# Target one-hots of the weighted sweeps moved from VectorE to ScalarE

## The chip, the cores and the metric

The kernel runs on one core of one Trainium2 chip. The metric is the device time of one execution in microseconds (us), as the median of three runs.

## The reference, cut to what matters

The reference is four graph layers in a row over 12,500 nodes of 32 features and 400,000 edges. Layers 0 and 3 are the ones that the change touches. For each edge a small network makes 256 path weights from the edge's features, the source node's row is multiplied with them and with the edge's four harmonics, and the message is added to the target node:

```python
h = jax.nn.relu(edge_feat @ W1 + b1)                 # layer 3: two silu layers of 64
w = (h @ W2 + b2).reshape(e, 4, MUL, MUL)
s_e, v_e = s[src], v[src]
m0 = ALPHA * (einsum('ei,eio->eo', s_e * sh0, w_000) + C110 * einsum('eim,em,eio->eo', v_e, sh1, w_110))
m1 = ALPHA * (einsum('ei,em,eio->eom', s_e, sh1, w_011) + einsum('eim,eio->eom', v_e * sh0, w_101))
out = segment_sum(concat(m0, m1), dst, num_segments=n)
```

Layers 1 and 2 (a coupled product and two graph convolutions) lie between them and are not touched. Edges come sorted by target.

## The kernel before, in words

Everything happens in `build`: a setup, `weighted_edges` for layer 0 ("first weighted sweep"), `coupled_edges`, two convolutions, and `weighted_edges` again for layer 3 ("second weighted sweep"), each followed by a phase over the nodes.

A weighted sweep walks over 628 blocks of 640 edges (5 tiles of 128 edges, an edge on a partition), four blocks a turn, in four ring slots. The edges of one block hit targets that lie close together, so each block sums its messages into a window of 64 nodes that starts at the block's lowest target. A pass over all blocks adds one window; the loop over passes runs as often as the widest block needs, and here the 628 blocks are walked once a sweep (3140 gathers of one tile each).

For each block:

- SyncE loads the block's source numbers and harmonics (`fill`, L546 and L547) once the message four blocks before is finished, and the edge features (`feed`, L551).
- GpSimd issues five indirect DMAs (L587), one for each tile, that gather the source rows. Before every second block it waits until TensorE has finished the weights two blocks before (`w_ready`).
- TensorE makes the hidden layer (`hidden_mm`: L603, and in the second sweep also L605), the path weights (`weight_mm`: L615, L619) and, for the block three before, the scatter (`scatter`, L626): five matrix products of messages with a one-hot of 128 edges by 64 window places.
- ScalarE applies the activation of the hidden layer (`layer`: L696; in the second sweep L694 and L696) and writes the output bias into the PSUM bank before the weights are accumulated there (`seed`, L704, 1344 columns). The seed of block b waits for VectorE's `to_s` of block b-2 (L803), which is the last reader of that bank, and `weight_mm` of block b waits for the seed.
- VectorE makes the one-hot (`one_hot`, L470), then waits for the gathered rows, scales them (L778, L779), multiplies with the weights (L788, L795, L803), sums (L791, L807, L808, L809), adds the window of an earlier block to the accumulator (L764) and finishes the message (L813).

VectorE's one-hot is one instruction for a block, a comparison for equality of the window's 64 numbers, the same for all tiles, with each edge's target relative to the block's lowest:

```python
return self.dve.tensor_tensor(
    dst[:, :, :], self.iota[:, None, :].broadcast_to([P, TILES, WINDOW]),
    self.k[local][...][:, :, None].broadcast_to([P, TILES, WINDOW]), ALU.is_equal)
```

The order on ScalarE is written out by hand. In the first sweep it is, for each block n: seed of n+3, hidden layer of n+4. In the second sweep (`deep`) it is, for each pair of blocks: four hidden activations (n+4 to n+6), and then the seeds of n+3 and n+4. TensorE in the second sweep likewise does the hidden products of two blocks at once, then the weights of n+3, and in the next block the weights of n+4.

## Time and profile before

| what | value |
|---|---|
| three runs | 14794.13, 14796.43, 14814.06 us; median 14796.43 us |
| profiled execution: span from first to last instruction | 14808.2 us, mean granted TensorE clock 0.683 |
| first weighted sweep: first and last gather start | 67.8 and 4177.2 us |
| second weighted sweep: first and last gather start | 10609.5 and 14715.2 us |
| TensorE, VectorE, GpSimd, ScalarE busy over the span | 85%, 83%, 63%, 39% |

The profiled execution's own time is its span of 14808.2 us; nothing else of it is recorded, and it lies 11.8 us above the median of the runs and within their extremes. Busy times are those of the engines' own instructions; the time of a GpSimd gather is that in which it makes the descriptors, and the transfer itself ends later. A row of a group of instructions gives the line, the engine, the operation, what it writes and reads, and the count, then the busy time and the mean of one in ns, then the idle time of the engine before them and what ended it. "issue" stands for idle time that the profile lays to no semaphore.

### The profile page before, as it was taken

What the parts mean: (1) busy time and instruction counts of PE and PEld (TensorE: products, weight loads), DVE (VectorE), ACT (ScalarE), POOL (GpSimd) and SP (SyncE); (2) the same over time, 40 slices, a digit from 0 to 9 for tenths busy, and PEclk for the clock granted to TensorE, in tenths of its full rate; (3) what the DMA queues carried; (4) which work ended last, traced back from release to release, by engine and by line L of the source; (5) the groups of instructions that cost most, each with busy time, mean ns of one, the idle gap of its engine ahead of it and who ended that gap; (6) DMA issues with size and microseconds to landing.
All of it is one profiled execution on the core that took longest, in us unless ns stands there. A gap on an engine that the chain in (4) does not pass through costs nothing. (4 is left out here: it accounts for less than half of the span.)

```text
span 14808.2 us, 303219 instructions
## 1 busy us (share of the span) xinstructions
PE 12584.4 (85%) x89467; PEld 9316.0 (63%) x89467; DVE 12265.3 (83%) x24377; ACT 5833.6 (39%) x12984; POOL 9308.0 (63%) x9516
## 2 busy tenths in 40 slices
PE   7999899999967777777777799799788888888888
PEld 4556555556557777777777677677555555555555
DVE  7888888888877777777777579579788888888887
ACT  2222222222234444444444576476433333333333
POOL 6777777777757777777777100100277777777775
PEclk6555655565655555555555699799777777777777
DMA  1111111111111111111111365365211111111111
GB/s 42 27 27 28 27 27 27 27 27 27 27 22 20 20 20 20 20 20 20 20 20 20 111 229 196 123 238 199 67 18 18 18 18 18 18 18 18 18 18 18
DMA packets 1127468, 699.79 MB, mean 47 GB/s; under 512 B 853602, under 2 KB 1063245, under 8 KB 1126862
## 3 DMA queue, kind: packets, MB, share of 16 engines
q1 hardware_dynamic: 823208, 542.05, 13.0%
q0 software_dynamic: 304160, 156.34, 7.4%
q8 instruction: 72, 1.18, 0.0%
q14 instruction: 28, 0.23, 0.0%
HBM read 681.29 MB, written 16.07 MB: 47 GB/s over the span
## 5 line engine op out<-in xcount | busy, mean ns | idle before, releaser
L587 POOL DMA_INDIRECT weighted_rows<-in_x,weighted_idx x3140 | 3143.0, 1001 | 1032.9 <-issue 890.4
L587 POOL DMA_INDIRECT weighted_rows<-x_after_convolved,weighted_idx x3140 | 3098.0, 987 | 1102.6 <-issue 920.8
L934 POOL DMA_INDIRECT coupled_rows<-x_after_weighted,coupled_idx x3125 | 2956.3, 946 | 962.1 <-issue 950.0
L704 ACT ACTIVATE weighted_weights_ps<-weighted_seeds 128x1344 f32<-128x1344 f32 x1263 | 1628.6, 1292 | 3732.7 <-DVE weighted_to_s L803 3669.4
L945 PE MATMUL coupled_win<-coupled_onehot,coupled_prod 128*125 128x64 f32 x12500 | 2462.2, 388 | 697.3 <-DVE coupled_prod L1138 696.8
L615 PE MATMUL weighted_weights_ps<-weighted_w_out,weighted_hidden 64*128 64x256 f32 x10096 | 2365.8, 570 | 741.7 <-ACT weighted_weights_ps L704 730.8
L945 PEld LDWEIGHTS coupled_win<-coupled_onehot,coupled_prod 128*125 128x125 f32 x12500 | 2406.6, 302 | 737.3 <-DVE coupled_prod L1138 737.0
L626 PEld LDWEIGHTS weighted_weights_ps<-weighted_onehot,weighted_prod 128*128 128x128 f32 x12560 | 2124.0, 259 | 789.8 <-issue 770.0
L626 PE MATMUL weighted_weights_ps<-weighted_onehot,weighted_prod 128*128 128x64 f32 x12560 | 2325.7, 352 | 0.0
L615 PEld LDWEIGHTS weighted_weights_ps<-weighted_w_out,weighted_hidden 64*128 64x128 f32 x10096 | 1483.7, 270 | 1294.9 <-issue 1184.7
L795 DVE TENSOR_TENSOR weighted_v_v<-weighted_weights_ps,weighted_scaled 128x320 f32<-128x320 f32 x3768 | 1954.1, 573 | 0.0
L1395 ACT ACTIVATE cells_rows<-cells_rows_ps 128x480 bf16<-128x480 f32 x2480 | 1414.6, 571 | 633.1 <-PE cells_rows_ps L1343 571.4
L603 PE MATMUL weighted_hid_ps<-weighted_feat,weighted_w_in 64*128 64x320 f32 x2534 | 1424.3, 653 | 0.0
L1016 ACT ACTIVATE u<-coupled_at_rank,coupled_src 128x64 bf16<-128x64 bf16 x3125 | 1040.0, 333 | 955.9 <-DVE coupled_at_rank L1117 955.9
L1356 PE MATMUL cells_sum_ps<-cells_to_dst,cells_rows 128*128 128x216 bf16 (+3 forms) x12400 | 1212.7, 229 | 4.3 <-issue 3.3
L1518 POOL DMA_INDIRECT conv_rows<-conv_rows,conv_idx x40 | 38.1, 953 | 1869.0 <-DMA conv_idx<-in_src_blocks 1857.4
L619 PE MATMUL weighted_weights_ps<-weighted_w_out,weighted_hidden 64*64 64x256 f32 x5048 | 1206.3, 569 | 0.0
L1343 PE MATMUL cells_rows_ps<-cells_parts,cells_from_row 125*64 125x96 bf16 x24800 | 1037.9, 216 | 120.7 <-DVE cells_from_row L1411 116.8
L1017 ACT ACTIVATE u<-coupled_at_rank,coupled_dst 128x64 bf16<-128x64 bf16 x3125 | 1039.1, 333 | 0.0
L803 DVE TENSOR_TENSOR weighted_to_s<-weighted_weights_ps,weighted_scaled 128x640 f32<-128x640 f32 x1256 | 1023.6, 815 | 0.0
L808 DVE TENSOR_REDUCE weighted_prod<-weighted_to_s 128x40 f32<-128x640 f32 x1256 | 1015.5, 809 | 0.0
L696 ACT ACTIVATE weighted_hidden<-weighted_hid_ps,weighted_b_mid 128x320 f32<-128x320 f32 x633 | 328.7, 519 | 1688.9 <-PE weighted_hid_ps L605 1688.9
(230 smaller groups left out, 15808.4 us busy)
## 6 DMA issues: line engine op xcount, KB each, us to landing
cells_src<-cell_sources SPq DMA_DIRECT2D x496, 800.0 KB
weighted_feat<-in_ef SPq DMA_DIRECT2D x635, 80.0 KB
weighted_rows<-in_x,weighted_idx POOLq DMA_INDIRECT x3140
weighted_rows<-x_after_convolved,weighted_idx POOLq DMA_INDIRECT x3140
coupled_rows<-x_after_weighted,coupled_idx POOLq DMA_INDIRECT x3125, 2.4
weighted_idx<-in_src_blocks SPq DMA_DIRECT2D x1264, 2.5 KB
weighted_sh<-in_sh SPq DMA_DIRECT2D x1264, 10.0 KB
coupled_sh<-in_sh SPq DMA_DIRECT2D x630, 22.5 KB
```

The costliest lines, as they stand in the source:

```text
L587: pool.indirect_dma_start(rows[s][:, t, :], None, table, bass.IndirectOffsetOnAxis(ap=idx[s][:, t:t + 1].bitcast(U32), axis=0))\
L603: mm = pe.matmul(to[:, 0:HALF], w_in[:, :], feat[slot][:, :], start=True, stop=True)
L615: pe.matmul(banks[bank][:, t * WPATHS:(t + 1) * WPATHS], hidden[slot][rows, at:at + P], w_out[rows, :], start=False, stop=True, skip_group ...
L619: mm = pe.matmul(banks[bank][rows, 2 * WPATHS:3 * WPATHS], hidden[slot][rows, at:at + HID], w_out[rows, :], start=False, stop=True, skip_g ...
L626: mm = pe.matmul(banks[bank][0:MSG, WIN_AT:WIN_AT + WINDOW], prod[slot][:, t, :], onehot[slot][:, t, :], start=False, stop=True, skip_grou ...
L704: nc.scalar.activation(banks[bank][:, 0:WIN_AT + WINDOW], seeds[:, :], ACT.Copy).then_inc(seeded, 1)
L795: last = dve.tensor_tensor(v_v[:, :, m * MUL:(m + 1) * MUL, :], w_vv, v_m[:, :, None, :].broadcast_to([P, TILES, MUL, MUL]), ALU.mult)
L934: pool.indirect_dma_start(rows[s][:, t, :], None, table, bass.IndirectOffsetOnAxis(ap=idx[s][:, t:t + 1].bitcast(U32), axis=0))\
L945: mm = pe.matmul(win_ps[s][0:OCH, c * WINDOW:(c + 1) * WINDOW], prod[s][:, t, c * OCH:(c + 1) * OCH], onehot[s][:, t, :], start=(t == 0), ...
L1016: nc.scalar.activation(at[:, t, 0, :], at_rank[:, t, :], ACT.Copy, scale=src1[:, t:t + 1])
L1356: mm = pe.matmul(sum_ps[h][:, 0:width], rows[b][:, c, :], to(h, width)[:, t, :], start=(t == 0), stop=(t == HALF_TILES - 1))
L1395: nc.scalar.activation(rows[b][:, :, 0:wide], rows_ps[b][:, 0:PACK * wide].rearrange("p (c f) -> p c f", c=PACK), ACT.Copy).then_inc(copie ...
```

## The change

ScalarE now makes the one-hot of the two weighted sweeps. For each of the five tiles one activation computes the absolute value of the window's numbers minus the edge's target, 64 columns, with the target as a bias for each partition; one more activation over all 320 columns computes the positive part of one minus that distance, which is 1 where the numbers are equal and 0 elsewhere. It is made two blocks ahead of the block that VectorE works on. TensorE's scatter waits for it by a new semaphore (`hot`). In the first sweep it stands between the hidden layer of the block before and the seed of n+3; in the second sweep one stands ahead of each of the two seeds of a pair. VectorE's order is the same without its one-hot; the window's numbers live on ScalarE and are moved on there, for which the last turn of a pass is written out by itself.

```diff
@@ Windows @@
-        dve.tensor_copy(iota[:, :], k["iota0"][:, :]).then_inc(stepped, 1)
+        self.numbers = 1 if iota is not None else 0
+        if self.numbers:
+            dve.tensor_copy(iota[:, :], k["iota0"][:, :]).then_inc(stepped, 1)
...
@@ weighted_edges @@
+        apart = sb("apart", [P, TILES, WINDOW])
+        distant, hot, numbered = sem("distant"), sem("hot"), sem("numbered")
-        VEC = 5
-        ZEROED = SLOTS + 2
+        VEC = 4
+        HOT_AHEAD = 2
+        ZEROED = SLOTS + 3
...
                 def scatter(b, slot, bank):
                     pe.wait_ge(msg_ready, b + 1)
+                    pe.wait_ge(hot, b + 1)
...
+                def one_hot(b, block, slot):
+
+                    rows = k["local"][:, bass.ds(block, 1), :].rearrange("p b t -> p (b t)")
+                    if not isinstance(b, int) or b > 0:
+                        act.wait_ge(hot, b)
+                    for t in range(TILES):
+                        step = nc.scalar.activation(apart[:, t, :], iota[:, :], ACT.Abs, bias=rows[:, t:t + 1], scale=-1.0)
+                    step.then_inc(distant, 1)
+                    act.wait_ge(distant, b + 1)
+                    nc.scalar.activation(onehot[slot][:, :, :], apart[:, :, :], ACT.Relu, bias=1.0, scale=-1.0)\
+                      .then_inc(hot, 1)
+
+                def next_numbers(p):
+                    nc.scalar.activation(iota[:, :], iota[:, :], ACT.Identity, bias=window_step[:, 0:1]).then_inc(numbered, 1)
+                    act.wait_ge(numbered, p + 2)
+
+                def turn(p, i, last):
+                    for s in range(SLOTS):
+                        n = (p * TURNS + i) * SLOTS + s
...
+                        if not deep:
+                            if last and s == SLOTS - HOT_AHEAD:
+                                next_numbers(p)
+                            one_hot(n + HOT_AHEAD, following(HOT_AHEAD), (s + HOT_AHEAD) % SLOTS)
+                            seed(n + BEHIND, (s + BEHIND) % 2)
+                            layers(n + SLOTS, s)
+                        elif s % PAIR == 1:
+                            for ahead in (4, 5):
+                                layer(n + ahead, (s + ahead) % SLOTS, 1)
+                                layer(n + ahead + 1, (s + ahead + 1) % SLOTS, 0)
+                            for ahead in (3, 4):
+                                if last and s + ahead - 1 == SLOTS:
+                                    next_numbers(p)
+                                one_hot(n + (ahead - 1), following(ahead - 1), (s + ahead - 1) % SLOTS)
+                                seed(n + ahead, (s + ahead) % 2)
...
                 act.wait_ge(ones, READY)
+                for b in range(HOT_AHEAD + deep):
+                    one_hot(b, b, b)
                 act.wait_ge(armed, 1)
...
-                with turns.flat() as g:
+                with act.Fori(0, turns.passes, 1) as p:
+                    with act.Fori(0, TURNS - 1, 1) as i:
+                        turn(p, i, False)
+                    turn(p, TURNS - 1, True)
...
-                win = Windows(dve, k, iota, base_f, base, stepped, (P, 1), BEHIND)
+                win = Windows(dve, k, None, base_f, base, stepped, (P, 1), BEHIND)
...
-                            win.one_hot(onehot[s], i * SLOTS + s).then_inc(vec, 1)
                             dve.wait_ge(gathered[s], g * (16 * TILES) + 16 * TILES)
```

## Rows read from the trace of the kernel before

**Rows 1.** Groups by line, 300 to 4100 us and 10700 to 14600 us: GpSimd's gathers.
```profile
L587 POOL DMA_INDIRECT weighted_rows<-in_x,weighted_idx x2908 | 2914.5, 1002 | 886.7 <-issue 823.9 <-PE weighted_weights_ps L626 49.1 <-DMA weighted_sh<-in_sh 13.7
...
L587 POOL DMA_INDIRECT weighted_rows<-x_after_convolved,weighted_idx x3000 | 2962.1, 987 | 939.1 <-issue 880.0 <-PE weighted_weights_ps L626 49.4 <-DMA weighted_sh<-in_sh 9.8
```
**Rows 2.** Line L587, whole execution: durations in ns (least, median, greatest), first and last start.
```profile
L587 POOL DMA_INDIRECT weighted_rows<-in_x,weighted_idx x3140: 943/947/1354, 67.8 to 4177.2; - x197
L587 POOL DMA_INDIRECT weighted_rows<-x_after_convolved,weighted_idx x3140: 942/947/1418, 10609.5 to 14715.2; - x197
```
**Rows 3.** Waits, 300 to 4100 us: who waited for whom, us in total, times, longest.
```profile
DVE weighted_vsh L778 <- DMA weighted_rows<-in_x,weighted_idx: 395.7, 573, 1.2
...
PE weighted_weights_ps L615 <- ACT weighted_weights_ps L704: 314.0, 248, 3.0
```
**Rows 4.** Timeline, first sweep: start us, duration us, engine, instruction, [idle before and its end].
```profile
2003.11 1.29 ACT L704 ACTIVATE weighted_weights_ps<-weighted_seeds 128x1344 f32<-128x1344 f32 x1 [4.89 <-DVE weighted_to_s L803]
...
2004.34 0.51 ACT L696 ACTIVATE weighted_hidden<-weighted_hid_ps,weighted_b_in 128x320 f32<-128x320 f32 x1
...
2005.00 0.48 DVE L470 TENSOR_TENSOR weighted_onehot<-weighted_iota,local 128x320 f32<-128x320 f32 x1
2005.03 1.27 POOL L587 DMA_INDIRECT weighted_rows<-in_x,weighted_idx  x1 [0.30 <-issue]
...
2006.34 0.28 DVE L778 TENSOR_TENSOR weighted_vsh<-weighted_rows,weighted_sh 128x120 f32<-128x120 f32 x1 [0.86 <-DMA weighted_rows<-in_x,weighted_idx]
...
2010.49 0.96 POOL L587 DMA_INDIRECT weighted_rows<-in_x,weighted_idx  x1 [0.30 <-issue]
2010.94 0.65 DVE L809 TENSOR_TENSOR weighted_prod<-weighted_v_v 128x480 f32<-128x480 f32 x1
```
**Rows 5.** Timeline, near 141 us and near 11059 us: gathers in other positions to the one-hot.
```profile
141.57 0.94 POOL L587 DMA_INDIRECT weighted_rows<-in_x,weighted_idx  x1 [0.30 <-issue]
141.80 0.48 DVE L470 TENSOR_TENSOR weighted_onehot<-weighted_iota,local 128x320 f32<-128x320 f32 x1
...
142.81 1.02 POOL L587 DMA_INDIRECT weighted_rows<-in_x,weighted_idx  x1 [0.30 <-issue]
142.94 0.32 DVE L779 TENSOR_TENSOR weighted_scaled<-weighted_rows,weighted_sh 128x160 f32<-128x160 f32 x1
...
11059.26 0.48 DVE L470 TENSOR_TENSOR weighted_onehot<-weighted_iota,local 128x320 f32<-128x320 f32 x1
...
11059.53 1.03 POOL L587 DMA_INDIRECT weighted_rows<-x_after_convolved,weighted_idx  x1 [0.30 <-issue]
```
**Rows 6.** Timeline, coupled sweep: two of ScalarE's activations of 128x64, one behind the other.
```profile
6503.29 0.33 ACT L1017 ACTIVATE u<-coupled_at_rank,coupled_dst 128x64 bf16<-128x64 bf16 x1
6503.53 0.33 ACT L1016 ACTIVATE u<-coupled_at_rank,coupled_src 128x64 bf16<-128x64 bf16 x1
```
**Rows 7.** Waits, 10700 to 14600 us (600 blocks), second sweep.
```profile
PE weighted_weights_ps L615 <- ACT weighted_weights_ps L704: 362.2, 177, 3.6
...
PE weighted_hid_ps L605 <- ACT weighted_first L694: 212.2, 299, 0.7
...
DVE weighted_s_v L788 <- PE weighted_weights_ps L626: 165.9, 92, 4.9
...
POOL weighted_rows L587 <- PE weighted_weights_ps L626: 49.4, 89, 2.2
```
**Rows 8.** Timeline, second sweep: ScalarE's seeds and the weights behind them, one pair.
```profile
12500.98 0.53 ACT L694 ACTIVATE weighted_first<-weighted_hid_ps,weighted_b_in 128x320 f32<-128x320 f32 x1 [0.20 <-PE weighted_hid_ps L603]
...
12501.41 1.29 ACT L704 ACTIVATE weighted_weights_ps<-weighted_seeds 128x1344 f32<-128x1344 f32 x1
...
12502.85 1.18 PE L615 MATMUL weighted_weights_ps<-weighted_w_out,weighted_hidden 64*128 64x256 f32 x8
...
12505.65 1.29 ACT L704 ACTIVATE weighted_weights_ps<-weighted_seeds 128x1344 f32<-128x1344 f32 x1 [2.95 <-DVE weighted_to_s L803]
...
12507.08 1.13 PE L615 MATMUL weighted_weights_ps<-weighted_w_out,weighted_hidden 64*128 64x256 f32 x8 [1.22 <-ACT weighted_weights_ps L704]
```
**Rows 9.** Busy us (count) of PE, PEld, DVE, ACT, POOL; granted clock, DMA share, GB/s.
```profile
300.00:4100.00 3800.00, 3484.68 (x13951) 2246.09 (x13949) 3383.82 (x8139) 1040.30 (x1164) 2913.37 (x2908) 0.60 0.16 27
10700.00:14600.00 3900.00, 3324.60 (x15598) 2052.91 (x15596) 3487.27 (x8401) 1320.63 (x1801) 2961.21 (x3000) 0.77 0.13 18
```

More of the change, by code:

```diff
@@ L445, in __init__ @@
             dve.memset(k["acc"][0:parts[0], 0:parts[1], :], 0.0).then_inc(stepped, 1)
-        dve.tensor_copy(iota[:, :], k["iota0"][:, :]).then_inc(stepped, 1)
+        self.numbers = 1 if iota is not None else 0
+        if self.numbers:
+            dve.tensor_copy(iota[:, :], k["iota0"][:, :]).then_inc(stepped, 1)
         dve.memset(base_f[:, :], float(NODES)).then_inc(stepped, 1)
-        dve.wait_ge(stepped, 3)
+        dve.wait_ge(stepped, self.numbers + 2)
         dve.tensor_copy(base_f[:, lead:lead + blocks], k["lo"][:, 0:blocks]).then_inc(stepped, 1)
-        dve.wait_ge(stepped, 4)
+        dve.wait_ge(stepped, self.numbers + 3)
         dve.tensor_copy(base[:, :], base_f[:, :]).then_inc(stepped, 1)
-        dve.wait_ge(stepped, 5)
+        dve.wait_ge(stepped, self.numbers + 4)
     def next_window(self, p):
         dve = self.dve
-        dve.tensor_scalar(self.iota[:, :], self.iota[:, :], float(WINDOW), None, ALU.add).then_inc(self.stepped, 1)
+        if self.numbers:
+            dve.tensor_scalar(self.iota[:, :], self.iota[:, :], float(WINDOW), None, ALU.add).then_inc(self.stepped, 1)
         dve.tensor_scalar(self.base_f[:, :], self.base_f[:, :], float(WINDOW), float(NODES), ALU.add, ALU.min)\
            .then_inc(self.stepped, 1)
-        dve.wait_ge(self.stepped, p * 3 + 7)
+        per_pass = self.numbers + 2
+        dve.wait_ge(self.stepped, p * per_pass + (per_pass + self.numbers + 3))
         dve.tensor_copy(self.base[:, :], self.base_f[:, :]).then_inc(self.stepped, 1)
-        dve.wait_ge(self.stepped, p * 3 + 8)
+        dve.wait_ge(self.stepped, p * per_pass + (per_pass + self.numbers + 4))
     def bases(self, at, count=SLOTS):
@@ L499, in weighted_edges @@
         seeds = sb("seeds", [P, WIN_AT + WINDOW])
-        iota = sb("iota", [P, WINDOW])
+        iota, window_step = sb("iota", [P, WINDOW]), sb("window_step", [P, 1])
+        apart = sb("apart", [P, TILES, WINDOW])
         base_f, base = sb("base_f", [1, BEHIND + BLOCKS]), sb("base", [1, BEHIND + BLOCKS], I32)
@@ new lines, in next_numbers @@
+                def next_numbers(p):
[4 more added lines that the diff above has]
+                        n = (p * TURNS + i) * SLOTS + s
+                        following = lambda j: (0 * SLOTS if last else (i + 1) * SLOTS) + (s + j - SLOTS) \
+                            if s + j >= SLOTS else i * SLOTS + (s + j)
+                        if not deep:
[13 more added lines that the diff above has]
+                                seed(n + ahead, (s + ahead) % 2)
@@ L710, in _ @@
                 turns = Turns(act, k)
+                nc.scalar.activation(iota[:, :], k["iota0"][:, :], ACT.Copy).then_inc(numbered, 1)
+                act.wait_ge(numbered, 1)
                 act.wait_ge(ones, READY)
+                for b in range(HOT_AHEAD + deep):
+                    one_hot(b, b, b)
                 act.wait_ge(armed, 1)
@@ L726, in _ @@
                         layers(b, b)
-                with turns.flat() as g:
-                    for s in range(SLOTS):
-                        n = g * SLOTS + s
-                        if not deep:
-                            seed(n + BEHIND, (s + BEHIND) % 2)
-                            layers(n + SLOTS, s)
-                        elif s % PAIR == 1:
-                            for ahead in (4, 5):
-                                layer(n + ahead, (s + ahead) % SLOTS, 1)
-                                layer(n + ahead + 1, (s + ahead + 1) % SLOTS, 0)
-                            for ahead in (3, 4):
-                                seed(n + ahead, (s + ahead) % 2)
+                with act.Fori(0, turns.passes, 1) as p:
+                    with act.Fori(0, TURNS - 1, 1) as i:
+                        turn(p, i, False)
+                    turn(p, TURNS - 1, True)
             @block.vector
@@ L745, in _ @@
                 dve.memset(w_mid[:, :], 0.0).then_inc(ones, 1)
+                dve.memset(window_step[:, :], float(WINDOW)).then_inc(ones, 1)
                 dve.wait_ge(params, PARAMS)
@@ L801, in _ @@
                             add_window(n, banks[s % 2], bases[s])
-                            dve.wait_ge(vec, n * VEC + 3)
+                            dve.wait_ge(vec, n * VEC + 2)
                             dve.tensor_tensor(to_s[:, :, :, :], w_s,
@@ L811, in _ @@
                                 v_v[:, :, :, 0:MUL // 2], v_v[:, :, :, MUL // 2:], ALU.add)
-                            dve.wait_ge(vec, n * VEC + 5)
+                            dve.wait_ge(vec, n * VEC + 4)
                             dve.tensor_tensor(prod[s][:, :, MUL + V_V:].rearrange("p t (o m) -> p t o m", m=3),
```

2 lines of the change are left out of this document (1 added, 1 removed).

## The prediction

> **What bounds the kernel now.** I read the waits of each weighted sweep first, then the groups by line, then the timeline of a few blocks, and last the busy times of the two sweeps. The reader is to look for the engine that never waits for another one. VectorE is not it: in the first sweep it stands 395.7 us in 573 of about 582 blocks until the gathered rows land, 0.68 us a block [rows 3]. TensorE is not it: it waits 314.0 us for seeds [rows 3]. GpSimd is. Its 2908 gathers take 1002 ns each and 886.7 / 2908 = 305 ns lie before each, nearly all of it "issue" [rows 1]. Five times 1307 ns is 6.53 us, and 3800 us / 581.6 blocks is 6.53 us too. In the second sweep it is 987 + 313 = 1300 ns, so 6.50 us a block, and again 3900 / 600 = 6.50 us. Both sweeps go at the pace of the gathers, 2 x 4.1 ms of the 14.8 ms. Taking 0.40 us of work from VectorE, which waits for rows anyway, would by itself give nothing in the first sweep.
>
> But the gathers are not all alike. The median is 947 ns, the mean 1002 and 987 ns, the greatest 1354 and 1418 ns [rows 1, 2]. The timeline shows where the long ones are: the gather that starts 0.03 us into VectorE's one-hot takes 1.27 us [rows 4]; one that starts 0.27 us into it takes 1.03 us; one that starts 0.23 us ahead of it takes 0.94 us [rows 5]. The excess is about what the one-hot still has to run from the gather's start (0.45 us left gives 0.32 us more, 0.21 us left gives 0.08). So I read it as the gather being held at its start until VectorE's one-hot is through. The same pair stands in each block of the first sweep's timeline, since GpSimd's gathers and VectorE's chain keep step with each other there.
>
> **The change part by part.**
>
> VectorE's one-hot goes (628 in a sweep). The hold of the gathers goes with it. First sweep: 3140 x (1002 - 947) = 173 us in all. Some of it is from other instructions: the gather at 142.81 us takes 1.02 us and starts just ahead of the scaling at 142.94 us [rows 5]. I leave a seventh of it there and take 150 us; the ends are 0 (the hold moves to another instruction) and 173 us. Second sweep: 3140 x (987 - 947) = 126 us, of which I take 100.
>
> The Trainium skill ("GPSIMD Engine Reference", 1. Specifications) says that GpSimd's SBUF interfaces are shared with VectorE and that VectorE instructions with two SBUF inputs contend with it. By that rule L778, L779, L809 and L813 hold a gather as well, and only the one-hot's share of the columns would come back. The trace agrees only in part: the gather at 2010.49 us has L809 (two SBUF inputs) begin 0.45 us into it and takes 0.96 us, no longer than the median [rows 4]. It is my first rival below.
>
> What is late next in the first sweep: GpSimd itself, at 5 x (947 + 305) = 6.26 us a block plus the rest of the holds, 6.30 us. VectorE: 6.53 - 0.68 = 5.85 us of its own, less the one-hot's 0.40 us (its 0.48 us with the usual overlap), 5.45 us. TensorE: 6.53 - 314.0 / 582 = 5.99 us at a clock of 0.60 [rows 3, 9]. None reaches 6.30 us.
>
> ScalarE gets six activations a block. A 128x64 activation takes 0.33 us and the next starts 0.24 us behind it [rows 6]; five are 4 x 0.24 + 0.33 = 1.29 us. The last one is 320 columns like L696, 0.53 us, behind its own semaphore; with the overlap or a small wait for it, the six take 1.65 to 1.9 us and I take 1.75. In the first sweep they lie in the gap ahead of the seed: 4.89 us idle before it, of which L696 at 2004.34 takes none [rows 4] (seed, L696, then 4.9 us of nothing). Cost zero; without that cover each block would pay up to 1.75 us. Behind the one-hot in ScalarE's queue stand the seed and then the hidden layer, and TensorE waits for both; both have over 3 us.
>
> In the second sweep the same six stand ahead of both seeds of a pair. The second seed has 2.95 us of idle time before it [rows 8], so its one-hot is covered. The first has none: it starts at 12501.41 as soon as L694 lets it, ends at 12502.70, and the weights start at 12502.85 [rows 8]. All of the 1.75 us but some 0.1 us goes into TensorE's path: 1.65 us a pair, 0.8 us a block. What can take it up is TensorE's idle time: 362.2 + 212.2 us over 600 blocks, 0.96 us a block, of which the 0.35 us before L605 stay [rows 7]. At an unchanged clock TensorE would need 6.50 - 0.96 + 0.35 + 0.8 = 6.70 us a block and would be the bound. The clock is what moves: of full speed TensorE used 3484.68 / 3800 x 0.60 = 0.55 in the first sweep and was granted 0.60; in the second it used 3324.60 / 3900 x 0.77 = 0.66 and was granted 0.77 [rows 9]. It was granted more where it had more to do. An estimate from that: 4% more work a second asks for about 0.80 to 0.84, and the 5.54 us of its own shrink by the 6% that are missing. So I expect the second sweep near GpSimd's pace, with more waits of GpSimd and VectorE for weights than the 49.4 and 165.9 us now [rows 7]: I charge 30 us. Second sweep: -100 + 30 = -70 us. Ends: -175 us (all holds and all 49.4 us of waits gone) and +125 us (6.70 us a block for 628 blocks against 6.50).
>
> Small things: the new wait on TensorE before the scatter is for something made two blocks before, zero. ScalarE makes two (three in the second sweep) one-hots before its first seed, 1.75 us each; at most 9 us, I take +5. The copy of the window's numbers and VectorE's setup cancel. The rest of the kernel is not touched.
>
> Sum: -150 - 70 + 5 = -215 us against the profiled execution's 14808.2 us, a ratio of 0.9855. The median of the runs is 11.8 us lower; 14796.4 x 0.9855 = 14582 us.
>
> **The rivals.**
>
> (a) The hold moves. Only part of the gathers' excess is the one-hot's own, and by the step that the engines keep, the next gather falls beside L813 or L809 instead. For it: the two sweeps are in step, and L813 comes just where the one-hot was. Against it: the 0.96 us gather beside L809. By columns the one-hot is 320 of 1200 that VectorE reads from two SBUF tensors in a block (120, 160, 480 and 120 in the others), 27%: 0.27 x (173 + 126) = 80 us back, less 35 us in the second sweep and at the start: 14750 us.
>
> (b) Slower: ScalarE's lump ahead of the first seed of each pair makes TensorE the bound of the second sweep. Its place is the 0.15 us between seed and weights at 12502.70; its price is 0.8 us of TensorE's time a block. It decides once the clock stays at its 0.77: then the second sweep costs +125 us, which with the first sweep's -150 and the start's +5 is still near even (14776 us); if the idle lumps also take the clock down to 0.70, TensorE's own 5.54 us grow by up to 0.77 / 0.70, say 0.5 us, another 315 us, and the total is 14796 - 150 + 125 + 315 + 5 = 15091 us. For it: the seed is already late there. Against it: the clock rose with the demand between the two sweeps.
>
> (c) More than the forecast: all holds go, TensorE keeps up, 14796 - 173 - 126 - 49 = 14450 us.
>
> (d) The activations need ScalarE's table reloaded in the second sweep, where the activation is another function. Two loads a block would cost over 1.6 ms. The Trainium skill ("ScalarE: Activation LUTs", Table sets) says that relu, abs and copy are in every set. I give it 1 in 100.
>
> **How the numbers follow.** The forecast (both sweeps near GpSimd's shorter pace) has 0.62, (a) 0.14, (b) 0.15 (0.08 about even, 0.07 clearly slower), (c) 0.08, (d) 0.01. The forecast's own range is 14500 to 14680 us. The range that is to hold 8 in 10 takes in (a) and leaves out the costlier part of (b), and the far part of (c): 14480 to 14790 us. About 0.2% (30 us) is what a measurement of this kernel can tell from no change. Faster by more: 0.62 + 0.08 + 0.10 of (a) = 0.80. Within: 0.10. Slower: 0.10.
>
> **What would show each step.** The first sweep's gathers with a mean near 950 ns and blocks of 6.28 to 6.32 us; 1.0 us would be (a). The waits of VectorE for rows in the first sweep grow to about 0.85 us a block (6.30 - 5.45), though it has less to do. In the second sweep the first seed of a pair starts 1.75 us behind L694, TensorE stands before L615 for it, and the granted clock is 0.80 or more; a clock at or under 0.77 with GpSimd waiting for L626 far over 50 us would be (b). ScalarE's six activations take 1.65 to 1.9 us. The prediction is wrong if the gathers stay long with the one-hot gone, or if the second sweep is not under 6.5 us a block.

## The result: 0.5% slower, faster in the first sweep and slower in the second

The changed kernel takes 14859.2 us in the median of 20 runs (14758.4 to 14935.7), the kernel before 14793.5 us in 20 runs of the same series (14717.9 to 14833.0). The ratio is 1.0048 with a 95% interval of 1.0029 to 1.0067: slower, by 66 us in the medians. The forecast was 14582 us.

The profiled execution of the changed kernel has a span of 14773.1 us, at the low end of its runs. A second one (`g2_after_again`) has 14988.9 us, above all 20 of them. The usual execution lies between the two, and what differs between them is what varies. The groups by line of the profiled execution answer to [rows 1]:

```profile
L594 POOL DMA_INDIRECT weighted_rows<-in_x,weighted_idx x2965 | 2849.6, 961 | 903.8 <-issue 880.6 <-DMA weighted_sh<-in_sh 14.0 <-PE weighted_weights_ps L634 9.1
...
L594 POOL DMA_INDIRECT weighted_rows<-x_after_convolved,weighted_idx x2926 | 2844.9, 972 | 1055.8 <-issue 854.8 <-PE weighted_weights_ps L634 195.9 <-DMA weighted_sh<-in_sh 5.2
```

In 300 to 4100 us the gathers take 961 ns where they took 1002, and 2965 of them fit in place of 2908. In 10700 to 14600 us they take 972 where they took 987, and yet only 2926 fit in place of 3000: GpSimd now stands 195.9 us until TensorE has finished weights, where it stood 49.4 us. The line of the gathers over the whole execution, with its first and last start (as [rows 2]):

```profile
L594 POOL DMA_INDIRECT weighted_rows<-in_x,weighted_idx x3140: 938/944/1408, 67.1 to 4051.4; - x197
L594 POOL DMA_INDIRECT weighted_rows<-x_after_convolved,weighted_idx x3140: 938/944/1437, 10483.7 to 14678.9; - x197
```

The first sweep went from 4109.4 to 3984.3 us (first to last start), the second from 4105.7 to 4195.2 us. In the second execution of the changed kernel they are 4003.6 and 4353.2 us:

```profile
L594 POOL DMA_INDIRECT weighted_rows<-in_x,weighted_idx x3140: 938/944/1438, 67.9 to 4071.4; - x197
L594 POOL DMA_INDIRECT weighted_rows<-x_after_convolved,weighted_idx x3140: 938/944/1427, 10532.5 to 14885.7; - x197
```

The waits of the second sweep of the profiled execution, 10700 to 14600 us (answers to [rows 7]; who waited for whom, us in total, times, longest):

```profile
DVE weighted_s_v L829 <- PE weighted_weights_ps L634: 419.4, 144, 6.1
PE weighted_weights_ps L622 <- ACT weighted_weights_ps L712: 392.3, 301, 2.0
...
POOL weighted_rows L594 <- PE weighted_weights_ps L634: 195.9, 109, 4.3
ACT weighted_weights_ps L712 <- DVE weighted_to_s L844: 121.6, 90, 2.0
```

VectorE waits for weights 419.4 us where it waited 165.9. ScalarE's idle time before seeds, while it waits for VectorE's `to_s`, is down to 121.6 us from 839.8 (L704 and L803 before, the same stretch), since the one-hots now fill it. Where TensorE's waits for seeds come from is in the timeline of one pair (start us, duration us, engine, instruction, [idle before and its end]; compare [rows 8]):

```profile
12507.95 0.53 ACT L702 ACTIVATE weighted_first<-weighted_hid_ps,weighted_b_in 128x320 f32<-128x320 f32 x1 [0.21 <-PE weighted_hid_ps L610]
...
12508.38 1.29 ACT L724 ACTIVATE weighted_apart<-weighted_iota,local 128x64 f32<-128x64 f32 x5
...
12509.69 0.47 ACT L727 ACTIVATE weighted_onehot<-weighted_apart 128x320 f32<-128x320 f32 x1
...
12510.07 1.28 ACT L712 ACTIVATE weighted_weights_ps<-weighted_seeds 128x1344 f32<-128x1344 f32 x1
...
12511.49 1.55 PE L622 MATMUL weighted_weights_ps<-weighted_w_out,weighted_hidden 64*128 64x256 f32 x8 [1.36 <-ACT weighted_weights_ps L712]
```

The first seed of the pair starts 1.69 us (12510.07 - 12508.38) later than the hidden activation lets it, and TensorE stands idle for 1.36 us until it is there. Before, the same seed started at once. The busy times and the clock of the two sweeps answer to [rows 9] (PE, PEld, DVE, ACT, POOL busy us with counts, granted clock, DMA share, GB/s):

```profile
300.00:4100.00 3800.00, 3507.59 (x14383) 2363.74 (x14381) 3240.12 (x7748) 2079.65 (x4770) 2848.86 (x2965) 0.61 0.16 28
10700.00:14600.00 3900.00, 3292.19 (x15228) 1970.51 (x15228) 3176.96 (x7613) 2248.47 (x5274) 2844.41 (x2926) 0.79 0.12 17
```

### The profile page after: what moved, and what is told of

Its sections match the earlier page's. It is cut to its first block and busy times, and to the rows that moved or that the text cites. A ratio compares the mean times of both kernels' runs of the same rounds, so it can differ in the third digit from the quotient of the medians.

```text
span 14773.1 us, 316409 instructions
## 1 busy us (share of the span) xinstructions
PE 12549.1 (85%) x89467; PEld 9325.4 (63%) x89467; DVE 11779.8 (80%) x23119; ACT 7925.5 (54%) x20554; POOL 9127.3 (62%) x9516
## 5 line engine op out<-in xcount | busy, mean ns | idle before, releaser
L594 POOL DMA_INDIRECT weighted_rows<-x_after_convolved,weighted_idx x3140 | 3051.0, 972 | 1239.4 <-issue 917.5
L594 POOL DMA_INDIRECT weighted_rows<-in_x,weighted_idx x3140 | 3018.4, 961 | 1031.8 <-issue 931.5
L622 PE MATMUL weighted_weights_ps<-weighted_w_out,weighted_hidden 64*128 64x256 f32 x10096 | 2320.6, 564 | 750.9 <-ACT weighted_weights_ps L712 733.7
L622 PEld LDWEIGHTS weighted_weights_ps<-weighted_w_out,weighted_hidden 64*128 64x128 f32 x10096 | 1449.5, 267 | 1312.2 <-issue 1185.2
L724 ACT ACTIVATE weighted_apart<-weighted_iota,local 128x64 f32<-128x64 f32 x6305 | 1627.3, 335 | 28.6 <-DVE weighted_seeds L794 21.3
L610 PE MATMUL weighted_hid_ps<-weighted_feat,weighted_w_in 64*128 64x320 f32 x2534 | 1361.2, 627 | 0.0
L704 ACT ACTIVATE weighted_hidden<-weighted_hid_ps,weighted_b_mid 128x320 f32<-128x320 f32 x633 | 328.2, 518 | 1509.7 <-PE weighted_hid_ps L612 1509.7
L819 DVE TENSOR_TENSOR weighted_vsh<-weighted_rows,weighted_sh 128x120 f32<-128x120 f32 x1256 | 359.8, 286 | 863.8 <-DMA weighted_rows<-in_x,weighted_idx 542.0
```

Of the source, the lines that this page charges most:

```text
L594: pool.indirect_dma_start(rows[s][:, t, :], None, table, bass.IndirectOffsetOnAxis(ap=idx[s][:, t:t + 1].bitcast(U32), axis=0))\
L610: mm = pe.matmul(to[:, 0:HALF], w_in[:, :], feat[slot][:, :], start=True, stop=True)
L622: pe.matmul(banks[bank][:, t * WPATHS:(t + 1) * WPATHS], hidden[slot][rows, at:at + P], w_out[rows, :], start=False, stop=True, skip_group ...
L724: step = nc.scalar.activation(apart[:, t, :], iota[:, :], ACT.Abs, bias=rows[:, t:t + 1], scale=-1.0)
```

## The experiments

Two theories stood against each other. B: the one-hot's place on ScalarE in the second sweep, ahead of the first seed of a pair, makes TensorE late, and that alone outweighs the gain. C: something common to both sweeps costs the time; D: not the place but the amount of ScalarE's work does. On the gain there was H: VectorE's one-hot holds gathers. In the table a sweep's length is from its first to its last gather start, one profiled execution each, which need not be a run near the median (`g1_reduce_alone`'s is the slowest of its ten, 14905.8 us); clock and GpSimd's wait for weights are of 10700 to 14500 us. A ratio compares with runs of the kernel before in the same series, whose medians were 14778.5 to 14807.3 us.

| run | ratio to before, 95% | first sweep | second sweep | clock | GpSimd's wait |
|---|---|---|---|---|---|
| before | 1 | 4109.4 | 4105.7 | 0.77 | 48.2 |
| changed kernel | 1.0048, 1.0029 to 1.0067 | 3984.3 | 4195.2 | 0.79 | 190.4 |
| g2_after_again (the same) | one run | 4003.6 | 4353.2 | 0.73 | 303.7 |
| e1_first_only | 0.9946, 0.9927 to 0.9965 | 4000.1 | 4100.5 | 0.78 | 57.1 |
| e2_second_only | 1.0153, 1.0114 to 1.0191 | 4076.6 | 4302.5 | 0.75 | 258.4 |
| e3_seed_first | 0.9943, 0.9923 to 0.9964 | 4002.2 | 4100.4 | 0.74 | 76.8 |
| e4_work_first | 1.0163, 1.0132 to 1.0194 | 4093.2 | 4322.7 | 0.74 | 288.2 |
| e5_work_second | 0.9998, 0.9978 to 1.0018 | 4083.1 | 4103.6 | 0.77 | 73.7 |
| h1_left_out | 0.9931, 0.9911 to 0.9952 | 4000.2 | 4063.7 | 0.76 | 55.4 |
| h2_one_input | one run | 3998.6 | 4081.3 | 0.77 | 96.7 |
| h3_two_plain | one run | 4102.6 | 4093.8 | 0.78 | 48.2 |
| f1_middle | 0.9926, 0.9909 to 0.9944 | 3997.3 | 4078.4 | 0.76 | 42.6 |
| f2_reduce | 0.9868, 0.9844 to 0.9892 | 3947.1 | 4013.3 | 0.79 | 67.6 |
| g1_reduce_alone | 1.0013, 0.9989 to 1.0037 | 3944.6 | 4311.4 | 0.70 | 331.9 |

### Each sweep by itself

`e1_first_only` and `e2_second_only` keep the old function beside the new one:

```diff
+def weighted_edges_vector(...):          # weighted_edges as before the change
...
-            weighted_edges(nc, a, k, "weighted3", ...)       # in e1_first_only; "weighted0" in e2_second_only
+            weighted_edges_vector(nc, a, k, "weighted3", ...)
```

> The one-hot is made by ScalarE in the first weighted sweep only; the second sweep is that of the kernel before. Theory B (ScalarE's six activations ahead of the first seed of each pair make TensorE late in the second sweep, and that alone turns the gain into a loss): the first sweep's gathers keep their mean near 961 ns and the sweep takes 3984 us from first to last gather as in the changed kernel, the second is again near 4106 us, so 120 us less than before, 14675 us, ratio 0.992. Theory C (the loss lies in something common to both sweeps, such as the longer program or a contention that the profiled run does not show): no gain, 14770 to 14830 us.

> The one-hot is made by ScalarE in the second weighted sweep only. Theory B: the whole loss is here, the changed kernel's plus the 125 us that the first sweep gave: 14790 + 66 + 125, near 14980 us, ratio 1.009 to 1.015, with VectorE waiting for weights over 400 us in the sweep. Theory C: half of the loss at most, under 14830 us.

Measured: 14701.6 us against 14778.5 for the first sweep alone, 14986.9 us against the same for the second alone. The loss is all in the second sweep, and it is larger by itself (+208 us) than the changed kernel's. Theory C is out. The first sweep's gain was 77 us in the medians and 109 us in the profiles, short of the 120 expected. The profile of the kernel before flatters it: in the four profiles that have the old first sweep (before, `e2`, `e4`, `e5`) it takes 4109.4, 4076.6, 4093.2 and 4083.1 us, 4091 us in the mean, and against that the gain is 91 us.

### The order on ScalarE, with the same work

```diff
                             for ahead in (3, 4):
-                                if last and s + ahead - 1 == SLOTS:
-                                    next_numbers(p)
-                                one_hot(n + (ahead - 1), following(ahead - 1), (s + ahead - 1) % SLOTS)
                                 seed(n + ahead, (s + ahead) % 2)
+                                if last and s + ahead - 1 == SLOTS:
+                                    next_numbers(p)
+                                one_hot(n + (ahead - 1), following(ahead - 1), (s + ahead - 1) % SLOTS)
```

> As the changed kernel, but in the second sweep each one-hot stands behind the seed of its step and not ahead of it: seed n+3, one-hot n+2, seed n+4, one-hot n+3. The work of ScalarE is the same. Theory B: the first seed is no longer late, the second one has its 2.8 us of idle time, the one-hot behind it has the time until TensorE's next hidden products; the second sweep comes to 3950 to 4050 us and the kernel to 14560 to 14620 us. Rival D (ScalarE's load as such, 8.5 us of work for a pair in 12.5, makes TensorE late wherever it stands): the second sweep stays at 4150 us or more and the kernel at 14800 us or more.

Measured: 14685.2 us against 14778.5. With the two lines in the other order the second sweep's loss is gone: GpSimd waits 76.8 us for weights, not 190 to 304. The timeline shows the seed directly behind the hidden activation again and the one-hot in the gap that follows:

```profile
12503.93 0.53 ACT L702 ACTIVATE weighted_first<-weighted_hid_ps,weighted_b_in 128x320 f32<-128x320 f32 x1 [0.21 <-PE weighted_hid_ps L610]
12504.35 1.29 ACT L712 ACTIVATE weighted_weights_ps<-weighted_seeds 128x1344 f32<-128x1344 f32 x1
...
12505.57 1.29 ACT L724 ACTIVATE weighted_apart<-weighted_iota,local 128x64 f32<-128x64 f32 x5
...
12506.89 0.47 ACT L727 ACTIVATE weighted_onehot<-weighted_apart 128x320 f32<-128x320 f32 x1
...
12509.59 1.29 ACT L712 ACTIVATE weighted_weights_ps<-weighted_seeds 128x1344 f32<-128x1344 f32 x1 [2.23 <-DVE weighted_to_s L844]
```

But the sweep only returned to its old length, 4100.4 us; the 3950 to 4050 us expected were missed, and so were the 14560 to 14620 us for the kernel.

### The price of the place, and of the amount

Both add to the kernel before, VectorE's one-hot kept, six activations of the same shapes once a pair, with an output that nothing reads.

```diff
+                def work(m):             # five Abs of 128x64, then one Relu of 128x320
+                    ...
                             for ahead in (3, 4):
+                                if ahead == 3:               # e5_work_second: 4
+                                    work(g * PAIR + (s // PAIR + 1))
                                 seed(n + ahead, (s + ahead) % 2)
```

> The kernel before, with VectorE's one-hot kept, and six activations of the same shapes added on ScalarE ahead of the first seed of each pair in the second sweep; what they write is not used. It measures the price of the work in that place alone, without the gathers' gain. Theory B: TensorE is 1.6 us later a pair, the second sweep grows by 150 to 300 us: 14940 to 15090 us. Theory C or D: the work in this place is hidden at least half, 14790 to 14860 us.

> The kernel before, with VectorE's one-hot kept, and the same six unused activations added once a pair in the second sweep, now ahead of the second seed of the pair and not of the first. Theory B (place, not amount): the second seed has 2.8 us of idle time before it, so at most a quarter of the price of the first place is seen, 14780 to 14840 us against 15018 us. Rival D (the amount): 14940 us or more.

Measured: 15018.0 us against 14778.5 in the first place, 14802.1 us against 14798.7 in the second. Ahead of the first seed 1.69 us of work cost 240 us of the kernel; ahead of the second seed the same work cost nothing that can be measured. The waits of GpSimd for weights, 10700 to 14500 us, of the first and then of the second kernel:

```profile
POOL weighted_rows L589 <- PE weighted_weights_ps L628: 288.2, 151, 4.5
```

```profile
POOL weighted_rows L589 <- PE weighted_weights_ps L628: 73.7, 102, 2.3
```

`e2_second_only`, with two one-hots a pair and VectorE's taken away, loses no more (208 us) than the one piece of work ahead of the first seed (240 us). That is theory B, shown; D is out.

How the late seed costs time is seen when TensorE's busy time is taken for each block (five gathers are a block). The rows are the busy times of `e4_work_first`, `g2_after_again` and `e3_seed_first`, 10700 to 14500 us:

```profile
10700.00:14500.00 3800.00, 3277.19 (x14364) 1954.12 (x14364) 3209.99 (x7740) 1664.39 (x3316) 2712.09 (x2769) 0.74 0.13 17
```

```profile
10700.00:14500.00 3800.00, 3291.92 (x14269) 1959.68 (x14269) 2973.05 (x7139) 2102.86 (x4942) 2692.18 (x2749) 0.73 0.13 17
```

```profile
10700.00:14500.00 3800.00, 3334.81 (x15188) 2057.20 (x15188) 3167.90 (x7601) 2271.17 (x5256) 2864.96 (x2924) 0.74 0.14 18
```

Before, TensorE worked 5.54 us of a block's 6.50 and was idle 0.96 us [rows 9]. In `e4_work_first` it works 5.92 us a block and is idle 0.94 us; in `g2_after_again` 5.99 and 0.92; in the other profile of the changed kernel, from the row of 10700 to 14600 us above, 5.63 and 1.04. So the idle time hardly grew. TensorE's work did, by 0.37 and 0.45 us where the granted clock was lower than before (0.74 and 0.73 against 0.77) and by 0.09 us at 0.79. (The ends of matrix products are modelled in the profile, so these are rough.) In `e3_seed_first` the clock is as low (0.74) and the work longer than before too (5.70 us), but there the idle time gives way, to 0.80 us, and the block still takes 6.50 us. With a seed that is late in every pair it did not give way. Whether the late seed itself lowers the clock is not shown.

### What holds a gather

All three start from the kernel before, with `onehot` set to zero once, in both weighted sweeps.

```diff
-                            win.one_hot(onehot[s], i * SLOTS + s).then_inc(vec, 1)
+                            dve.sem_inc(vec, 1)                                                    # h1_left_out
+                            dve.tensor_reduce(unused[:, :, 0], onehot[s][:, :, :], AX, ALU.add)...  # h2_one_input
+                            dve.tensor_tensor(unused[:, :, :], plain[:, :, :], onehot[s][:, :, :], ALU.add)...  # h3_two_plain
```

> The kernel before without VectorE's one-hot in both weighted sweeps (the scatter multiplies with zeros set once, so the output misses the sums of layers 0 and 3). No work on ScalarE is added. Theory H (VectorE's one-hot holds the gather that starts inside it): the gathers' mean falls in both sweeps from 1001 and 987 ns to 950 to 965 ns, the first sweep to 3980 us and the second to 3990 to 4020 us, the kernel to 14550 to 14620 us. Rival I (the shorter first sweep of the changed kernel comes from ScalarE's or TensorE's new rhythm, not from the missing hold): gathers stay at 985 ns or more, 14750 us or more.

> As the run with the one-hot left out, with a sum over 320 columns (one SBUF input, 0.48 us like the one-hot) in its place, its result unused; the output misses the sums of layers 0 and 3. If only instructions with two SBUF inputs hold a gather, the first gather of a block stays at 950 to 1020 ns and the first sweep at 3980 to 4000 us. If VectorE's being busy there is enough, the first gather takes 1180 ns again and the sweep 4100 us.

> As the run with the one-hot left out, with an addition of two SBUF tiles of 320 columns in its place, both read straight through, no input repeated along its last axis; its result is unused, and the output misses the sums of layers 0 and 3. If any two SBUF inputs hold the gather: first gather 1180 ns, first sweep 4100 us. If it takes an input that is repeated, as the one-hot's is (L809, with two plain inputs, did not hold a gather): first gather 950 to 1020 ns, 3980 to 4000 us.

Groups by line of GpSimd's gathers, 300 to 4000 us. One-hot left out:

```profile
L587 POOL DMA_INDIRECT weighted_rows<-in_x,weighted_idx x2913 | 2813.3, 966 | 887.9 <-issue 866.3 <-DMA weighted_sh<-in_sh 13.1 <-PE weighted_weights_ps L626 8.5
```

One input in its place:

```profile
L588 POOL DMA_INDIRECT weighted_rows<-in_x,weighted_idx x2914 | 2812.8, 965 | 888.1 <-issue 863.1 <-DMA weighted_sh<-in_sh 15.8 <-PE weighted_weights_ps L627 9.1
```

Two inputs in its place, read straight through:

```profile
L588 POOL DMA_INDIRECT weighted_rows<-in_x,weighted_idx x2839 | 2835.0, 999 | 865.2 <-issue 813.4 <-PE weighted_weights_ps L627 38.4 <-DMA weighted_sh<-in_sh 13.4
```

The three differ in one instruction a block. With one SBUF input and the same length the gathers are as short as with no instruction there (965 and 966 ns); with two SBUF inputs they are as long as with the one-hot (999 ns). The first gather of each block of the first sweep takes 1023 ns in the mean without an instruction there, 1019 ns with one input and 1183 ns with two. It takes no repeated input, as I had thought possible. `h2_one_input` and `h3_two_plain` are one run each, so their times stand for little; that the gathers are held or not is seen in some 600 blocks of each. The Trainium skill ("GPSIMD Engine Reference", 1. Specifications) says just this, that VectorE instructions with two SBUF inputs contend with GpSimd; the runs agree, and they put a price to it here. The kernel without a one-hot, 14699.0 us against 14804.0, is also the ceiling of what taking it from VectorE alone can give: 105 us. I had expected 14550 to 14620 us. Its second sweep takes 4063.7 us, not the 3990 to 4020 expected, with gathers of 974 ns. Over the whole second sweep, 449 gathers start inside the addition L809 (L812 in this run) and take 75 us more than they would at 944 ns; before there were 242 of them and 31 us.

### A place in which it is free, and the rest of the hold

In `f1_middle` both one-hots of a pair, now those of n and n+1, stand between the hidden activations (and ScalarE makes one, not three, ahead of the second sweep):

```diff
                             for ahead in (4, 5):
                                 layer(n + ahead, (s + ahead) % SLOTS, 1)
                                 layer(n + ahead + 1, (s + ahead + 1) % SLOTS, 0)
+                                if ahead == 4:
+                                    for j in (0, 1):
+                                        if last and s + j == SLOTS:
+                                            next_numbers(p)
+                                        one_hot(n + j, following(j), (s + j) % SLOTS)
                             for ahead in (3, 4):
-                                ...                          # next_numbers and one_hot
                                 seed(n + ahead, (s + ahead) % 2)
```

> As the changed kernel, but in the second sweep both one-hots of a pair (those of n and n+1) stand between the first two and the last two hidden activations, where ScalarE of the changed kernel waits 1418 us in 293 pairs, 4.8 us each, for TensorE. Theory B: nothing that TensorE waits for is behind them for long, so the second sweep comes to 3990 to 4060 us and the kernel to 14580 to 14640 us, better than with the one-hots behind the seeds (14685 us). Rival D (any 3.5 us of ScalarE a pair are felt, wherever they stand): 14680 us or more.

Measured: 14691.0 us against 14804.0, ratio 0.9926. That is the ceiling set by `h1_left_out` (0.9931), so ScalarE makes the one-hot for nothing there; it is not told apart from `e3_seed_first` (0.9943), whose interval overlaps. The expected 14580 to 14640 us were missed, as that ceiling lies above them, and so were the 3990 to 4060 us for the second sweep (4078.4). The time falls where rival D had put it (14680 us or more), but not by D's cause: with no work on ScalarE at all the kernel is no faster.

What was left to take is seen in the first sweep of the changed kernel. Timeline near 2001 us:

```profile
2001.00 0.65 DVE L850 TENSOR_TENSOR weighted_prod<-weighted_v_v 128x480 f32<-128x480 f32 x1
...
2001.29 1.17 POOL L594 DMA_INDIRECT weighted_rows<-in_x,weighted_idx  x1 [0.30 <-issue]
```

The addition (L809 of the kernel before) also reads two SBUF inputs, and a gather that starts inside it is held too. `f2_reduce` is `f1_middle` with this addition written as a sum over pairs, which reads one input:

```diff
-                            dve.tensor_tensor(
+                            dve.tensor_reduce(
                                 prod[s][:, :, MUL:MUL + V_V].rearrange("p t (o i) -> p t o i", i=MUL // 2),
-                                v_v[:, :, :, 0:MUL // 2], v_v[:, :, :, MUL // 2:], ALU.add)
+                                v_v[:, :, :, :].rearrange("p t o (q i) -> p t o i q", q=2), AX, ALU.add)
```

> As the run with both one-hots of a pair in the middle, but L809's addition of two halves of one SBUF tile is written as a sum over pairs: one SBUF input of 960 columns, about 1.05 us against 0.65. Theory K (L809 took over a part of the one-hot's hold, since it also reads two SBUF inputs): the first gather of a block falls from 1022 to 960 to 990 ns and the first sweep from 3997 to 3950 to 3970 us; VectorE's wait for rows, 552 us, pays the 0.4 us a block. In the second sweep VectorE's own 5.4 us grow to 5.8 and it catches up more slowly behind late weights: 4040 to 4110 us. The kernel at 14620 to 14700 us. Rival L (VectorE's longer chain is felt): the first sweep at 4000 us or more, the kernel over 14700 us.

Measured: 14582.9 us against 14798.7, ratio 0.9868. It beats both kernels. Its two groups of gathers, 300 to 4000 and 10700 to 14500 us:

```profile
L594 POOL DMA_INDIRECT weighted_rows<-in_x,weighted_idx x2951 | 2802.0, 950 | 899.2 <-issue 863.9 <-PE weighted_weights_ps L634 18.3 <-DMA weighted_sh<-in_sh 17.1
...
L594 POOL DMA_INDIRECT weighted_rows<-x_after_convolved,weighted_idx x2980 | 2833.3, 951 | 943.2 <-issue 868.9 <-PE weighted_weights_ps L634 67.6 <-DMA weighted_sh<-in_sh 6.7
```

Hardly a gather is held any more (950 ns), and the first sweep takes 3947 us, 6.29 us a block. The sum over pairs itself takes more of VectorE, and it can, since VectorE waits for rows:

```profile
L852 DVE TENSOR_REDUCE weighted_prod<-weighted_v_v 128x480 f32<-128x960 f32 x594 | 688.7, 1159 | 0.0
```

The second sweep did better than expected, 4013.3 us, and so did the kernel (14620 to 14700 us were expected): VectorE's longer chain was not felt there. To see what is the addition's own share, the same edit was put on the kernel before alone:

> The kernel before (one-hot on VectorE, nothing added to ScalarE) with L809 alone written as the sum over pairs with one SBUF input. Theory K (L809's hold matters only where it inherits the one-hot's place): the one-hot still holds the first gather, 1150 to 1190 ns, and the first sweep takes 4080 to 4110 us; the kernel 14740 to 14830 us. Rival M (L809 held gathers all along and the whole gain of the best kernel is its): the first sweep falls under 4040 us and the kernel under 14700 us.

Measured: 14828.7 us against 14807.3, ratio 1.0013, no difference. Theory K has the kernel's time right and the rest wrong: the first gather of a block takes 944 ns, not 1150 to 1190, and the first sweep 3944.6 us, as short as in `f2_reduce`, as rival M said. M is wrong on the kernel. Its groups of gathers and then its busy times, 300 to 4000 us and 10700 to 14500 us:

```profile
L587 POOL DMA_INDIRECT weighted_rows<-in_x,weighted_idx x2953 | 2801.0, 949 | 900.2 <-issue 853.6 <-PE weighted_weights_ps L626 40.8 <-DMA weighted_sh<-in_sh 5.8
...
L587 POOL DMA_INDIRECT weighted_rows<-x_after_convolved,weighted_idx x2793 | 2662.9, 953 | 1137.1 <-issue 787.8 <-PE weighted_weights_ps L626 331.9 <-DMA weighted_sh<-in_sh 17.4
```

```profile
300.00:4000.00 3700.00, 3404.66 (x14174) 2307.71 (x14172) 3679.76 (x8266) 1055.66 (x1181) 2800.10 (x2953) 0.62 0.18 28
10700.00:14500.00 3800.00, 3365.64 (x14522) 2066.95 (x14522) 3499.80 (x7820) 1231.39 (x1677) 2662.87 (x2793) 0.70 0.13 17
```

The one-hot is still on VectorE and the gathers are not held (949 ns): VectorE is busy 3679.76 of 3700 us, waits for no row any more, and runs its one-hot at another moment of GpSimd's round (timeline near 2002 us):

```profile
2001.95 0.96 POOL L587 DMA_INDIRECT weighted_rows<-in_x,weighted_idx  x1 [0.30 <-issue]
2002.00 0.49 DVE L470 TENSOR_TENSOR weighted_onehot<-weighted_iota,local 128x320 f32<-128x320 f32 x1
```

The gather starts 0.05 us ahead of the one-hot. In this first sweep not one of the 3140 gathers starts inside the one-hot; in the kernel before 498 do, and take 1234 ns in the mean. So the hold is a matter of position, and the one-hot need not leave VectorE for the first sweep's gain. That it is the landing of a gather which sets VectorE's rhythm, as long as it waits for rows, and so puts the end of its chain on the start of the next block's gather, fits the traces but was not tested by itself. The price comes in the second sweep, 4311.4 us in this profile: VectorE works 3499.80 us for 2793 gathers, 6.27 us a block, as much as five gathers take (5 x 1.25 us), so it has nothing left to catch up with after late weights. In `f2_reduce` it is 5.93 us. One-hot and sum of pairs belong together, as there.

### The changed kernel a second time

> The changed kernel once more, for a second profile: its profiled execution of 14773 us lies 86 us under the median of its 20 runs. If the second weighted sweep makes the difference between its executions, an execution of 14840 to 14900 us has a second sweep of 4260 to 4320 us, a granted clock in it under 0.78, and a first sweep within 20 us of 3984 us. If the difference is spread over the kernel, the second sweep is within 30 us of 4195 us.

It ran 14990.7 us, above the range foreseen, and so is its second sweep, 4353.2 us; the first is 4003.6 us. The two profiled executions differ by 215.8 us, of which the second sweep makes 158, the first 19 and what lies between the two 29; most of the other 10 come behind the second sweep. The granted clock in the second sweep is 0.79 in the one and 0.73 in the other. The 20 runs show the same: the shortest (14758.4 us) has a mean clock of 0.690 and the longest (14935.7 us) one of 0.677. Why it differs from one execution to the next stays open.

## Why the prediction was wrong

**What bounds the kernel** was right. GpSimd's gathers set the pace of both sweeps of the kernel before, and taking VectorE's work away is worth only what it does to them: `h2_one_input` keeps VectorE as busy as before and still has the short first sweep.

**The hold of the gathers**, -150 us in the first sweep and -100 in the second, had the right sign and mechanism and was too large. Measured in the first sweep: 125, 106, 109, 107 and 112 us against the one profile of before in five executions with the work on ScalarE, 109 us with the one-hot left out (87 to 106 us against the mean of the four old first sweeps). A step that failed is "I leave a seventh of it there": at 961 ns a gather 44 of the 173 us stayed, at the 966 ns of the other runs 60 us, a third, because L809 came into the one-hot's place. Counted over the trace, 484 gathers of the changed kernel's first sweep start inside it, and 111 did before. That was rival (a)'s mechanism, and I had put it aside by a wrong reading. The gather of 0.96 us beside L809 [rows 4] started 0.45 us ahead of it; what is held is a gather that starts inside. The trace of the kernel before has such a case (timeline near 12405 us):

```profile
12405.46 0.65 DVE L809 TENSOR_TENSOR weighted_prod<-weighted_v_v 128x480 f32<-128x480 f32 x1
...
12405.52 1.41 POOL L587 DMA_INDIRECT weighted_rows<-x_after_convolved,weighted_idx  x1 [0.30 <-issue]
```

The gather starts 0.06 us into L809 and takes 1.41 us. The gather of 1.02 us at 142.81 us [rows 5], which I laid to the scaling that starts behind it, started inside L778 as well, another instruction with two SBUF inputs:

```profile
142.73 0.28 DVE L778 TENSOR_TENSOR weighted_vsh<-weighted_rows,weighted_sh 128x120 f32<-128x120 f32 x1 [0.45 <-DMA weighted_rows<-in_x,weighted_idx]
```

The one-hot was no special instruction; it only stood where the gathers began. In the second sweep leaving the one-hot out gave 42 us in the profile, and in the changed kernel the gathers together are 3140 x (987 - 972) = 47 us shorter, not 100.

**ScalarE's cost**: 1.65 to 1.9 us were forecast for the six activations, 1.69 us measured. That they are free in the first sweep was right (TensorE's wait for seeds there is 286.3 us against 314.0). That they are free ahead of the second seed of a pair was right (`e5_work_second`). That they go into TensorE's path ahead of the first seed was right too.

**The charge for the second sweep** is the step that failed and decided. I put +30 us on a delay that I had myself worked out as 1.65 us a pair, on the estimate that the clock would rise to 0.80 to 0.84 because it had been higher where TensorE had more to do. It did not: 0.79 in the profiled execution and 0.73 in the second of the changed kernel, 0.75 in `e2_second_only`, 0.74 in `e4_work_first`, against 0.77 before. Two sweeps with different programs are no measurement of how the clock answers to a delay. TensorE's own work a block, which was to shrink by 6% from 5.54 us, was 5.63 us in one execution and 5.99 us in the other. In place of the +30 us GpSimd waited 146.5 us longer for weights (195.9 against 49.4), and 255.5 us longer in the second execution (303.7 against 48.2, in a stretch 100 us shorter). In place of -70 us the second sweep gave +90 and +248 us in two executions, and +197 us in `e2_second_only`; the price of 125 us that I had put on an unchanged clock was near the 137 us (90 + 47) of the profiled execution, at 0.79.

So it was rival (b), with the place that it named. At an unchanged clock I had priced it at about even; with the clock fallen to 0.70, at 15091 us. The median of 14859 us lies between. I had given it 0.15, and the clearly slower part 0.07.

**The start's +5 us** was not told apart. The table reload of rival (d) did not happen: the second sweep has no such loads between its activations.

## What to carry to other kernels

On an engine that works in order, the place of added work counts, not its amount: look for the instruction in front of which that engine never waits, and put nothing there. The same six activations cost 240 us ahead of one seed and nothing ahead of the next, and the idle time before each of them was in the profile. Where gathers are issued by GpSimd and set the pace, look at how long the issues take against the shortest ones, and at which VectorE instructions with two SBUF inputs they start inside; one input and more columns can be cheaper for the kernel, as in `f2_reduce`, if VectorE has the time for it, as it had not in `g1_reduce_alone`.

## What the runs showed of the hardware

A gather's issue of 0.94 to 0.95 us became 0.46 us longer (1.41 us) when it started inside a VectorE instruction with two SBUF inputs, and no longer inside one with one input of the one-hot's length (`h2_one_input`: 128 gathers of the first sweep start inside it and take 944 ns in the mean). The hold grows with what that instruction still has to run. In the four gathers shown that start inside L809 or the one-hot, that was 0.59, 0.45, 0.36 and 0.21 us, and the gather took 0.46, 0.32, 0.23 and 0.08 us longer: each time 0.13 us less. An instruction that starts behind the gather does not hold it (0.96 us at 2001.95 us in `g1_reduce_alone` and at 2010.49 us [rows 4]). How often a hold happens depends on how the two engines fall into step: removing work from VectorE moved the hold to another instruction, and adding 0.5 us of work took the gathers out of the one-hot.

The granted clock of TensorE did not rise reliably where TensorE was later: 0.79 and 0.73 in two executions of the changed kernel, against 0.77 before, and 0.70 in the second sweep of `g1_reduce_alone`. What moves it between its two levels (1.2 and 2.4 GHz) here was not found.
